# First pair of subsequences starts with 22 projection halves around its first q projection; down-weight loads, row statistics, gates and the last epilogue are placed anew

## The diff under test

It does these things.

- The first pair places its 96 raw halves otherwise. Ahead of the q projection of g = 0 stand 12 (were 8), behind it 10 (were 8); the four between g = 0 and g = 1 are gone, each projection half of g = 1 is followed by one (were 2), and each attention block of g = 1 takes eight (were 7). Eight are left for the end in both.
- The weight casts come in the order gate/up groups 0 to 3, wq, groups 4 and 5, wk, wv, wo (was 0, 1, wq, 2, 3, wk, wv, 4, 5, wo). The stores of the 16-bit weights are reordered.
- Gates of the first pair (tanh, times, up) work on one PSUM bank of 512 columns instead of two at once, so there are twice as many operations of half the size, and each bank is released on its own.
- Row statistics for the second pair begin earlier (raw halves 54 and 76 instead of 65 and 80); in later pairs four of the eight statistics are spread behind the attention blocks instead of in front of them.
- One down load goes ahead of the transposes, the q weights of the second pass are loaded between down loads, and the first gate/up load of the stage goes behind eight down loads.
- In the last pair the multiplication and addition of the epilogue are done by VectorE instead of GpSimd.
- In pairs 1 to 7 one of the two down units moves behind the second group of transposes.

```diff
@@ -93,6 +93,13 @@
     return 96 * sp + n + 1
+def hid_n(sp, hc):
+    return HCN * (sp + 1) + hc if sp else 2 * hc
 def half_n(sp, e):
     ps, jj = divmod(e, 12)
...
@@ -150,11 +157,11 @@
 RAW_N = [RAW_AT[:_i + 1].count(RAW_AT[_i]) for _i in range(NGRP)]
 RAW_ALL = [RAW_AT.count(_s) for _s in range(6)]
-RAW_FIRST, RAW_PROJ, RAW_MID = 8, 2, 4
-RAW_FILL = (2, 2, 1, 1, 1)
+RAW_FIRST, RAW_PROJ = (12, 10), 1
+RAW_FILL = ((2, 2, 1, 1, 1), (2, 2, 2, 1, 1))
 FILL = ((3, 3, 2, 2, 1), (3, 3, 3, 2, 1), (3, 3, 3, 2, 1), (3, 3, 3, 2, 0))
 START, MORE = 2, 1
-RAW_STAT, RAW_ROOT, RAW_AP = (65, 80), (70, 86), (71, 88)
+RAW_STAT, RAW_ROOT, RAW_AP = (54, 54, 55, 55, 76, 77, 80, 81), (58, 84), (59, 88)
 FIRST_ORDER = (4, 5, 6, 7, 0, 1, 2, 3)
 STAT_STAGE = 5
 ROOT_STAGE, AP_STAGE = (14, 8), (16, 10)
...
@@ -444,7 +452,7 @@
                                  XN[tt][:, 512 * dc:512 * dc + 512],
                                  start=(dc == 0), stop=(dc == DCN - 1))
                 i.then_inc(ra_done, 1)
-                holder[b] = (hid_done, 2 * p + h + 1) if kind else (gt_done, 2 * p + h + 1)
+                holder[b] = (hid_done if kind else gt_done, 2 * (2 * p + h) + tt + 1)
             def down_unit(sp, n):
                 ps = n // 24
...
@@ -616,12 +624,13 @@
                 xn_transpose(sp, range(8 if sp == 0 else 4))
                 if sp == 0:
-                    fill(RAW_FIRST)
+                    fill(RAW_FIRST[0])
                 else:
                     if sp > 1:
                         group_c(sp - 1, NGRP - 1)
-                    fill(START)
+                    fill(START // 2)
                     xn_transpose(sp, range(4, 8))
+                    fill(START // 2)
                 for u in range(2):
                     g = 2 * sp + u
                     for kind in ("q", "k", "v"):
...
@@ -632,13 +641,11 @@
                             if g == 0 and eh == 0 and kind != "q":
                                 first_transpose("q" if kind == "k" else "k")
                         if g == 0 and kind == "q":
-                            fill(RAW_FIRST)
+                            fill(RAW_FIRST[1])
                     if g > 1:
                         fill(MORE)
                     for qb in range(TCN):
-                        attend(g, qb, fill, RAW_FILL if sp == 0 else FILL[qb])
-                    if g == 0:
-                        fill(RAW_MID)
+                        attend(g, qb, fill, RAW_FILL[g] if sp == 0 else FILL[qb])
                 if sp == 0:
                     fill(8 * NPAIR - at[0])
                 else:
...
@@ -751,12 +758,14 @@
             def raw_half(n):
                 p, r = divmod(n, 8)
                 h = r // 4
-                if r % 4 == 1:
-                    f = 2 * p + h
+                if r % 4 < 2:
+                    tt = r % 2
+                    f2 = 2 * (2 * p + h) + tt
                     a.wait_ge(ra_done, n + 1)
-                    if f > 0:
-                        a.wait_ge(gt_done, f)
-                    a.activation(THR, bank(4, 2), AF.Tanh, scale=HALF_G).then_inc(th_done, 1)
+                    if f2 > 1:
+                        a.wait_ge(gt_done, f2 - 1)
+                    a.activation(THR[:, 512 * tt:512 * tt + 512], bank(4 + tt), AF.Tanh, scale=HALF_G
+                                 ).then_inc(th_done, 1)
                 for half in range(2):
                     if n == RAW_ROOT[half]:
                         second_root(half)
...
@@ -769,7 +778,9 @@
                     return
                 e = ep_n(sp, n // 24, tc)
                 a.wait_ge(un_done, un_n(sp, n))
-                if e > 4:
+                if sp == LAST and n >= 24:
+                    a.wait_ge(lx_done, 4 * (n // 24 - 1) + tc + 1)
+                elif e > 4:
                     a.wait_ge(ax_done, e - 4)
                 a.activation(gb_at(tc), bank(4 + tc), AF.Tanh, scale=HALF_Y).then_inc(yt_done, 1)
...
@@ -998,34 +1007,32 @@
                 p, r = divmod(n, 8)
                 h, kind, tt = r // 4, r // 2 % 2, r % 2
                 f = 2 * p + h
-                hid = HID[:, 1024 * f:1024 * f + 1024]
-                if tt == 1 and kind == 0:
-                    if h == 0:
-                        sums(2 * p)
-                    v.wait_ge(th_done, f + 1)
-                    if f == 0:
+                o = 1024 * f + 512 * tt
+                hid = HID[:, o:o + 512]
+                if kind == 0:
+                    v.wait_ge(th_done, 2 * f + tt + 1)
+                    if f == 0 and tt == 0:
                         v.wait_ge(ln_ap, 8)
-                    if f in (16, 20):
+                    if f in (16, 20) and tt == 0:
                         v.wait_ge(wa_st["k", f // 4 - 4], 16)
                         v.wait_ge(pj_done, pj_n("k", 1, 1, 3))
-                    if f == 22:
+                    if f == 22 and tt == 0:
                         v.wait_ge(ln_ap, 16)
-                    v.scalar_tensor_tensor(hid.bitcast(BF16), THR, 1.0, bank(4, 2), ALU.add, ALU.mult
-                                           ).then_inc(gt_done, 1)
-                    if h == 1:
-                        differences(2 * p)
-                elif tt == 1:
-                    if h == 0:
-                        sums(2 * p + 1)
+                    v.scalar_tensor_tensor(hid.bitcast(BF16), THR[:, 512 * tt:512 * tt + 512], 1.0,
+                                           bank(4 + tt), ALU.add, ALU.mult).then_inc(gt_done, 1)
+                else:
                     v.wait_ge(ra_done, n + 1)
-                    v.wait_ge(gt_done, f + 1)
-                    v.scalar_tensor_tensor(hid, bank(6, 2), RAW_SCALE, hid.bitcast(BF16),
+                    v.wait_ge(gt_done, 2 * f + tt + 1)
+                    v.scalar_tensor_tensor(hid, bank(6 + tt), RAW_SCALE, hid.bitcast(BF16),
                                            ALU.mult, ALU.mult).then_inc(hid_done, 1)
-                    if h == 1:
-                        differences(2 * p + 1)
+                if h == 0 and tt == 0:
+                    sums(2 * p + kind)
+                elif h == 1 and tt == 1:
+                    differences(2 * p + kind)
+                for at in range(8):
+                    if RAW_STAT[at] == n:
+                        second_stat(at)
                 for half in range(2):
-                    if RAW_STAT[half] <= n < RAW_STAT[half] + 4:
-                        second_stat(4 * half + n - RAW_STAT[half])
                     if n == RAW_ROOT[half]:
                         second_scale(half)
...
@@ -1033,9 +1040,20 @@
                 tc = unit(sp, n)[1]
                 if tc is None:
                     return
-                v.wait_ge(yt_done, ep_n(sp, n // 24, tc))
+                ps = n // 24
+                e = ep_n(sp, ps, tc)
+                v.wait_ge(yt_done, e)
                 v.scalar_tensor_tensor(gb_at(tc), gb_at(tc), 1.0, bank(4 + tc), ALU.add, ALU.mult
                                        ).then_inc(yg_done, 1)
+                if sp == LAST:
+                    u, dh = divmod(ps, 2)
+                    a_n = 8 * sp + 4 * u + tc
+                    v.wait_ge(yg_done, e)
+                    v.wait_ge(s_ev, 2 * a_n + dh + 1)
+                    v.tensor_tensor(gb_at(tc), gb_at(tc), sbs(a_n, dh), ALU.mult).then_inc(lg_done, 1)
+                    v.wait_ge(xe_ld[tc], 16 * (4 * sp + ps + 1))
+                    v.wait_ge(lg_done, 4 * ps + tc + 1)
+                    v.tensor_tensor(xe_at(tc), gb_at(tc), xe_at(tc), ALU.add).then_inc(lx_done, 1)
             def factor_sums(sp, qb):
...
@@ -1184,9 +1202,9 @@
                                 "p (ec t) -> p ec t", ec=DCN)).then_inc(tk_ev, 1)
                         v.wait_ge(eb_ld, 16)
                     for qb in range(TCN):
-                        attend(g, qb, fill, RAW_FILL if sp == 0 else FILL[qb])
-                    if g == 0:
-                        fill(RAW_MID)
+                        attend(g, qb, fill, RAW_FILL[g] if sp == 0 else FILL[qb])
+                        if 1 < sp < LAST and u == 0:
+                            ln_stat(sp + 1, 2 + qb)
                 if sp == 0:
                     fill(8 * NPAIR - at[0])
                 else:
...
@@ -1263,19 +1281,26 @@
                     s.dma_start(IDT[:, :], id_in).then_inc(id_ld, 16)
             for c in range(4):
                 s.dma_start(x_first(4 + c), x_rows(1, c)).then_inc(x0_ld[4 + c], 16)
+            store_gu(0)
+            store_gu(1)
             store_wa("q", 0)
             store_wa("q", 1)
             s.dma_start(EB[:, :].rearrange("p (c n) -> p c n", c=2),
                         eb_in.rearrange("c p n -> p c n")).then_inc(eb_ld, 16)
-            store_gu(0)
-            store_gu(1)
             store_gu(2)
             store_gu(3)
-            for kind in ("v", "k", "o"):
-                store_wa(kind, 0)
-                store_wa(kind, 1)
-            for i in range(4, 10):
-                store_gu(i)
```

(96 more changed lines are left out.)

## What the kernel has to compute

```python
xn = _layernorm(x, axis=-1)
q = _l2norm(proj(Wq)); k = _l2norm(proj(Wk)); v = proj(Wv)      # 16 heads of 64, x is (32, 2048, 1024)
attn = softmax(q k^T + bias)          # bias: ALiBi, window of 128 keys
s = einsum('btd,ed->bte', attn v, Wo)
gate = einsum('bsd,hd->bsh', xn, w_gate / 127)                  # hidden 3072, weights are int32
up = einsum('bsd,hd->bsh', xn, w_up / 127)
ffn = einsum('bsh,dh->bsd', silu(gate) * up, w_down / 127)
out = x + s * silu(ffn)
```

## Baseline

| | |
|---|---|
| Time, median of 3 | 3361.28 us (3507.36, 3157.45, 3361.28) |
| Profiled execution, its own time | 3155.37 us |
| Its span on the slowest core (of 8: 3133.5 to 3153.8) | 3153.8 us |
| TensorE busy, matmuls | 3010.2 us (95%) |
| VectorE busy | 1714.7 us (54%) |
| ScalarE busy | 1438.5 us (46%) |
| GpSimd busy | 560.2 us (18%) |
| Mean granted TensorE clock on that core | 0.982 |
| Moved by DMA | 598.20 MB, 190 GB/s on the mean |

### Profiler output for the unedited kernel

One profiled execution on the slowest core, in us unless ns is written; L12 is line 12 of the kernel. 1 busy time (PEld: TensorE's weight loads), 2 busy tenths in 40 slices (PEclk: granted clock), 3 DMA queues, 4 the chain that ended last, 5 costly groups with the idle time before them and its releaser, 6 DMA issues.

```text
span 3153.8 us, 54719 instructions; the slowest of 8 cores (3133.5 to 3153.8 us)
## 1 busy us (share of the span) xinstructions
PE 3010.2 (95%) x17696; PEld 1415.1 (45%) x17696; DVE 1714.7 (54%) x2426; ACT 1438.5 (46%) x2116; POOL 560.2 (18%) x688
## 2 busy tenths in 40 slices
PE   7899899999999999999999999999999999999997
PEld 3444344444444444444444444444444444444443
DVE  6446544477554664556735566455655467444751
ACT  3334444446444554446534465444644455444430
POOL 1000003210033002130021300312003210023006
PEclk9889999999999999999999999999999999999999
DMA  9956598565684646757556566565666655574535
GB/s 200 220 154 162 157 237 219 167 225 193 187 230 157 232 161 192 224 171 223 158 172 212 187 217 182 181 190 197 205 185 200 185 194 185 158 205 158 203 126 171
DMA packets 273312, 598.20 MB, mean 190 GB/s; under 512 B 145040, under 2 KB 145040, under 8 KB 255888
## 3 DMA queue, kind: packets, MB, share of 16 engines
q1 hardware_dynamic: 227792, 445.77, 45.4%
q0 software_dynamic: 45248, 148.93, 17.9%
HBM read 520.16 MB, written 70.25 MB: 187 GB/s over the span
## 4 chain that ended last, share of the span: by engine, by line
PE 81%; DMA 7%; issue 4%; DVE 4%; ACT 3%; POOL 1%; another core or an unknown queue 0%; SPq 0%; DVEq 0%; ACTq 0%; POOLq 0%
PE psA L411 20%; PE psB L468 17%; PE psA L481 14%; PE psB L481 14%; PE psA L598 7%; PE psB L443 5%; DMA WD<-wdT_s 3%; PE psA L549 2%; PE psA L568 2%; DMA WA<-wqT_s 1%; PE psA L579 1%; ACT PT L817 1%; DVE PT L1070 1%; DVE SQ L1123 1%; DMA WS<-guT_s 1%
## 5 line engine op out<-in xcount | busy, mean ns | idle before, releaser
L468 PE MATMUL psB<-WD,HID 128*128 128x512 f16 x2704 | 638.6, 382 | 30.4 <-DMA WD<-wdT_s 23.3
L1070 DVE TENSOR_TENSOR PT<-PT,EB 128x1024 bf16<-128x1024 bf16 x248 | 199.2, 819 | 483.2 <-ACT PT L786 482.6
L411 PE MATMUL psA<-WA,XN 128*128 128x512 f16 x1984 | 439.8, 382 | 9.2 <-DMA WA<-wkT_s 5.6
L468 PEld LDWEIGHTS psB<-WD,HID 128*128 128x128 f16 x2704 | 250.1, 98 | 318.1 <-issue 45.1
L1457 POOL TENSOR_TENSOR GB<-GB,SBS 128x512 f32<-128x512 f32 x128 | 149.0, 1164 | 971.1 <-DVE GB L1037 969.4
L786 ACT ACTIVATE PT<-psA 128x1024 bf16<-128x1024 f32 x248 | 240.3, 1021 | 148.6 <-PE psA L549 148.6
L411 PEld LDWEIGHTS psA<-WA,XN 128*128 128x128 f16 x1984 | 193.6, 98 | 249.7 <-issue 29.3
L721 ACT ACTIVATE SQ<-psA 128x512 f32<-128x512 f32 x256 | 152.9, 598 | 250.3 <-PE psA L411 234.5
L957 DVE TENSOR_REDUCE STAT<-SQ 128x8 f32<-128x512 f32 x256 | 175.0, 684 | 122.7 <-ACT SQ L721 114.6
L598 PE MATMUL psA<-WA,AOF 128*128 128x512 bf16 x1024 | 236.0, 384 | 4.6 <-DMA WA<-wo 4.6
L411 PE MATMUL psA<-XS,XN 128*128 128x512 f16 x896 | 198.0, 379 | 0.0
(11 more groups left out here) (197 smaller groups left out, 4778.2 us busy)
## 6 DMA issues: line engine op xcount, KB each, us to landing
WD<-wdT_s SPq DMA_DIRECT2D x328, 256.0 KB, 3.7
WS<-guT_s SPq DMA_DIRECT2D x56, 896.0 KB, 5.3
QF<-guT_s SPq DMA_DIRECT2D x56, 896.0 KB, 5.7
KV<-guT_s SPq DMA_DIRECT2D x56, 896.0 KB, 5.3
XE<-x POOLq DMA_DIRECT2D x128, 256.0 KB, 6.5
out<-XE POOLq DMA_DIRECT2D x128, 256.0 KB, 3.8
XE<-x POOLq DMA_DIRECT2D x60, 512.0 KB, 7.2
WA<-woT_s SPq DMA_DIRECT2D x30, 1024.0 KB, 7.6
```

Source lines behind the costliest of these rows:

```text
L411: i = t.matmul(bank(tc), XN[u][:, 512 * dc + 128 * tc:512 * dc + 128 * tc + 128], w[:, 512 * dc:512 * dc + 512], start=(dc == 0), stop=(dc ...
L468: i = t.matmul(bank(4 + tc), hid_at(hc, u, tc), wh_at(sp, e)[:, o:o + 512], start=(hc == 0), stop=(hc == HCN - 1))
L1070: v.tensor_tensor(PT[:, o:o + 1024], PT[:, o:o + 1024], EB[:, o:o + 1024], ALU.mult).then_inc(em_done, 1)
```

## Expected

The prediction took TensorE to bound the kernel, with only its gaps able to close. Its terms, 6 + 3 + 11 + 3 + 1 = 24 us at best, were cut to 17 off 3155, giving 3138 us, range 3108 to 3168.

## Timing with the edit

Change in run time: -1.0%.

| | before | after |
|---|---|---|
| Ratio of after to before | | 0.9896 (95% interval 0.9857 to 0.9935) |
| Median of 20 runs | 3181.27 us | 3154.48 us |
| Span of the profiled execution, slowest core | 3153.8 us | 3112.3 us |
| Spans of the eight cores | 3133.5 to 3153.8 us | 3097.3 to 3112.3 us |
| TensorE busy, slowest core | 3010.2 us | 3000.6 us |

The ratio is 1.04% less, about 33 us of 3155. The medians of all runs hold executions that ran some per cent longer than others of the same kernel, so the ratio and the spans are what to go by. The spans fell by more, 41.5 us on the slowest core: a single core often has a stretch at a lower granted clock, and the time is that of the slowest core.

A forecast was written before the change was run, and what follows sets the result against it.

The forecast's parts named there:

- loads that only trade waits: Respaced loads that swap one wait for another; for them the 24 us sum was cut to 17 us.
- TensorE bounds the kernel and only its gaps can close: Whole kernel: matmuls fill 3010 of 3154 us and stay unchanged; only gaps, 144 us in all, can close.
- Down loads: half of the waits, 11 us: Later pairs: respaced loads may take half of the 23.3 us of waits for down weights, 11 us.
- First attention block: wo's wait is traded for one on groups 6 and 7, counted as zero: First pair: wo's 4.6 us wait goes, but TensorE waits again for groups 6 and 7 behind wo; zero gain.
- Attention blocks of g = 1, 6 us: First pair: four more halves fill waits for normalised rows, 8.8 us in five waits; 6 us taken.
- Gates and earlier statistics, 3 us: First pair: single-bank gates and earlier statistics take 3 of the 4.3 us of waits on the gate.
- Spread row statistics in later pairs, 3 us: Later pairs: spread statistics take about 3 of the 10.5 us of waits for masked scores.
- Last epilogue on VectorE saves a microsecond or two: Last pair: VectorE's epilogue saves a microsecond or two, entered as 1 us in the sum.
- The strongest way to slower: First attention block waits some 12 us for groups 6 and 7, later weights queue, low clock costs 10 more: 3180 us.

## Looking back

### Why the prediction held, and which of its steps missed

The forecast was 17 us less, from 3155 to 3138 us, within 3108 to 3168. Measured were 33 us less (ratio 0.9896, 0.9857 to 0.9935). The direction was right and the range held, but the range was wide. The gain is about twice the forecast and lies above the 24 us that the terms summed to "at best"; the 7 us taken off that sum for loads that only trade waits were not needed.

The main cause: most of the gain comes from the order of SyncE's loads in the later pairs, and most of the rest from the placement of work in the first pair. The kernel before with the new load order alone took 0.9923 of its time (0.9898 to 0.9947), about 24 us less; with the new placement of the first pair alone it took 0.9955 (0.9931 to 0.9979), about 14 us less. The last epilogue on VectorE costs 5 us in its own stage: given back to GpSimd, that stage of the changed kernel fell from 112.9 to 107.7 us. That 24 + 14 - 5 makes 33 is closer than the intervals allow one to expect, as each ratio is uncertain by 7 us or more either way. On cores with a mean granted clock of 0.989 or more, the whole change took 39 us off (3136.1 to 3097.4 us), the load order alone 25 and the placement alone 11.5.

- **TensorE bounds the kernel and only its gaps can close.** Right but for the clock. The second pair begins at 379.9 us before and 358.5 us after (means of the cores without a long low-clock stretch there). Once gaps behind the first 30 us and the time lost at low clock are taken off, 332.5 and 332.2 us of that are left.
- **Down loads: half of the waits, 11 us.** The mechanism was right, the size was not, and this is the term that was mis-sized most. Nearly all of the waits went: 22.6 us in ten waits in pairs 2 to 6 on core 3 before, none there with the load order alone and at most 2.8 us on any core, and those five pairs fell from 1892.2 to 1867.4 us. The prediction halved the waits, counting on some loads only trading waits. But the q weights that were pushed back were not needed for a whole attention pass, and cost 1.8 us of waits in place of 22.6.
- **Clock behind a wait: not in the sum at all.** In the first pair a gap costs more than its length. Core 3 before, around its wait of 6.9 us for wo (to 133.1 us) and its wait of 3.9 us for a gate (to 368.6 us), with the stretch, its length, the busy time of TensorE, of its weight loads, VectorE, ScalarE and GpSimd, the granted clock, the DMA share and GB/s:

```profile
130.00:138.00 8.00, 4.90 (x13) 1.80 (x14) 0.00 (x0) 0.60 (x1) 0.00 (x0) 0.57 1.06 199
138.00:148.00 10.00, 7.36 (x61) 3.28 (x58) 5.80 (x10) 4.79 (x5) 0.00 (x0) 0.99 1.01 271
365.00:369.00 4.00, 0.38 (x2) 0.22 (x3) 1.75 (x3) 2.15 (x2) 0.53 (x1) 1.00 1.10 268
369.00:376.00 7.00, 7.00 (x26) 2.86 (x25) 2.42 (x4) 1.02 (x1) 0.00 (x0) 0.76 0.70 143
```

  The clock records show half clock, 1.2 of 2.4 GHz, for 7 us from 131 us, while the wait for wo still ran and behind it, and for 3 us from 370 us, a microsecond behind the wait for the gate. The Trainium skill, TensorE: Matmul & The Clock Gate, in its part on the HAM clock gate, says that the low clock is the default and activity lifts it; these rows agree, with 0.57 around a wait and 0.99 after work had gone on. From 30 us to the start of the second pair, gaps fell from 36.1 to 21.8 us; up to that start, the time lost at low clock (length of each low period times the missing share, an upper bound) fell from 11.4 to 4.5 us: means of the six cores before and the eight after that have no long stretch at 0.81 there. So 14 us fewer gaps went with 7 us fewer lost to a slow clock, in the profiles where the first pair ended 21 us earlier.
- **First attention block: wo's wait is traded for one on groups 6 and 7, counted as zero.** The trade was seen rightly: core 3 waits 7.2 us for group 6 where it had waited 6.9 us for wo. Nothing shows that zero was wrong. Waits for wo, the gate/up groups and wq in the first pair fell from 13.9 to 8.3 us on the mean, but they were 13.5 us in the changed kernel with its last epilogue back on GpSimd, whose first pair is the same program. Casting groups 6 and 7 ahead of wo moved the start of the second pair by 0.6 us.
- **Attention blocks of g = 1, 6 us.** The mechanism was right, the size somewhat high. The waits for normalised rows in these four blocks, 7.6 us on core 3, are all gone, but 3.9 us of waits for the next thing in the chain are new there, the transposed attention output that the output projection reads. That leaves 3.7 us.
- **Gates and earlier statistics, 3 us.** Waits on gates fell by 3.2 us, from 4.8 to 1.6, of which the placement with two-bank gates already gave 1.2. A gain of the single banks in time was not separated from the spread of the first stage between the two profiles of the same first pair, which was 7 us.
- **Spread row statistics in later pairs, 3 us.** Missed. From 420 us on, waits for masked scores were 11.8 us before and 12.1 us after, means of the eight cores; pairs 2 to 6 took 1870.3 us with the whole change and 1867.4 us with the load order alone. Two things that were not in its sum nearly cancel there: the waits between the two down units at the start of a pair, 4.2 us over these pairs, are gone, and 5.2 us of waits for v weights are new.
- **Last epilogue on VectorE saves a microsecond or two.** Wrong in sign. What the prediction saw is there, and larger: behind the last matmul 14.1 us are left instead of 21.3. But the two added operations stand in front of the one that frees the PSUM bank, which then comes every 2.27 us instead of every 0.87, so TensorE waits 7.5 us more and runs part of the stage at half clock; its matmuls end 12 to 13 us later, and the stage is 5 us longer. The Trainium skill, GPSIMD Engine Reference, in its section on performance versus the Vector engine, gives a ratio of 1.96 for an fp32 addition of 2048 elements a row; the addition of 512 here took 1.26 us on GpSimd and 0.69 us on VectorE in this stage, a ratio of 1.8. But on which engine it is cheaper was not the question.

The strongest way to slower had three parts. Two came and were small: the wait for group 6 is there, 2.5 to 8.0 us on the eight cores and not 12, and later weights did wait, the v weights for 5.2 us. The third, a longer stretch at a low clock, hardly came: 159 us at 0.81 on two cores after, 148 and 155 us on two cores before.

### What to carry to other kernels

When a queue that runs in program order feeds TensorE, list for each transfer when its data is needed, and move large transfers that are needed late behind small ones that are needed next; here ten short waits for one tile went almost in full. Before moving an operation to a faster engine, look at which operation of that engine frees a PSUM bank, and how far apart the banks fill: what is saved at the very end, 7 us here, can be lost twice over before it. Count a gap of TensorE of several microseconds with the slow matmuls around it. When a wait is gone, look one step further in the same chain before booking all of it. And compare waits for weights over all cores and over two executions: here the same first pair waited 8.3 us for them in one profile and 13.5 in another.

### What the runs showed of the hardware

Waits of 4 us and more in the first pair went with 3 to 10 us at half clock, beginning up to 6 us before the wait ended or just behind it, in the kernel before and in the changed one. Shorter waits close together did it too: in the last stage of the changed kernel, core 3 waited 0.9, 1.7 and 1.6 us within 6 us and had 7 us at half clock from the end of the second on.

Apart from that, some cores ran for 148 to 159 us at a granted clock of 0.81 with TensorE busy for 93 to 99% of the stretch: cores 4 and 5 between 96 and 255 us in the kernel before (with 3 to 10 us of it at half clock), cores 0 and 1 from 401 to 560 us in the changed one. Those cores took 9 to 20 us longer for the stage in question. The stretch came in different places in executions of different kernels, and what brings it was not tried.
